# A graph network layer: be2 written into each tile's bank by ScalarE, and the triangle of equal pairs made by VectorE

## The diff under test

ScalarE copies be2, held in a row tile of its own, into the bank of each tile from the third on (`put_be2`), once the message two tiles earlier has been read from that bank; TensorE's first matmul of the tile then adds to what the bank holds, and the matmul with be2 is left out. The first two tiles keep it. ScalarE's copy of the pairs and GpSimd's triangle become one multiplication on VectorE, from the bank with the triangle `later`. The scratch tile of `read_found` has two places in place of four.

```diff
+    SEEDED = 2
+        be2_row = sb("be2_row", [P, H])
-            scrap, found = eb("scrap", [RP, J, P]), eb("found", [RP, RT])
+            scrap, found = eb("scrap", [RP, 2, P]), eb("found", [RP, RT])
...
# GpSimd
-            def earlier_only(n):
-                pool.wait_ge(s["same_hi_copied"], n + 1)
-                pairs = same_hi[:, n % 2, :, :]
-                nc.gpsimd.affine_select(out=pairs, in_=pairs, compare_op=ALU.is_gt, fill=0.0, base=0,
-                                        pattern=[[0, J], [1, RP]], channel_multiplier=-1
-                                        ).then_inc(s["same_hi_ready"], 1)
...
# ScalarE
+            def put_be2(n):
+                if SEEDED <= n < RT:
+                    act.wait_ge(s["msg_ready"], n - 1)
+                    nc.scalar.activation(z_bank[n % 2][0:RP, :], be2_row[0:RP, :], ACT.Copy).then_inc(s["z_seeded"], 1)
...
-            def copy_pairs(n):
-                act.wait_ge(s["pairs_mm"], n + 1)
-                need(act, "find_mm", n - 1)
-                nc.scalar.activation(same_hi[:, n % 2, :, :], pairs_bank(), ACT.Copy).then_inc(s["same_hi_copied"], 1)
...
                 if more:
                     split_attr(m + 1)
+                put_be2(tick_of(m, 1))
...
                 base_step(tick_of(m, 0))
+                put_be2(tick_of(m, 2))
                 if more:
                     hidden(m + 1, 0)
                     hidden(m + 1, 1)
                 if sort_slot(m, 1) is not None:
                     after_sort_slot(sort_slot(m, 1))
                 base_step(tick_of(m, 1))
+                put_be2(tick_of(m, 3))
                 if more:
                     hidden(m + 1, 2)
                     hidden(m + 1, 3)
                 if sort_slot(m, 2) is not None:
                     after_sort_slot(sort_slot(m, 2))
                 base_step(tick_of(m, 2))
+                put_be2(tick_of(m + 1, 0))
...
# TensorE, layer2
-                need(pe, "msg_ready", n - 1)
+                seeded = n >= SEEDED
+                need(pe, "z_seeded", n + 1 - SEEDED)
...
-                    pe.matmul(bank, hi[:, k, :], we2_lo[:, k, :], start=(k == 0), stop=False)
-                    pe.matmul(bank, hi[:, k, :], we2_hi[:, k, :], start=False, stop=False)
+                    pe.matmul(bank, hi[:, k, :], we2_lo[:, k, :], start=(k == 0 and not seeded), stop=False,
+                              skip_group_check=seeded)
+                    pe.matmul(bank, hi[:, k, :], we2_hi[:, k, :], start=False, stop=False, skip_group_check=seeded)
...
-                    pe.matmul(bank, lo[:, k, :], we2_hi[:, k, :], start=False, stop=False)
-                if n:
+                    mm = pe.matmul(bank, lo[:, k, :], we2_hi[:, k, :], start=False, stop=(k == C - 1 and seeded),
+                                   skip_group_check=seeded)
+                if seeded:
+                    mm.then_inc(s["ef_mm"], 1)
+                elif n:
                     layer2_bias(n)
...
# VectorE
+            def earlier_only(n):
+                dve.wait_ge(s["pairs_mm"], n + 1)
+                need(dve, "find_mm", n - 1)
+                nc.vector.tensor_tensor(same_hi[:, n % 2, :, :], pairs_bank(),
+                                        later[0:RP, 0:RP].unsqueeze(1).broadcast_to([RP, J, RP]), ALU.mult
+                                        ).then_inc(s["same_hi_ready"], 1)
+
             def after_sort_slot(n):
+                if n < ROUNDS:
+                    earlier_only(n)
                 if n:
                     read_found(n - 1)
```

More of the change, by code:

```diff
@@ L140, in gnn_kernel @@
         wn1_hi, wn1_lo = sb("wn1_hi", [P, C, H], F32R), sb("wn1_lo", [P, C, H], F32R)
-        be2_raw, be2_hi, be2_lo = (rows[:, 3, n, :] for n in range(3))
+        be2_hi, be2_lo = (rows[:, 3, n, :] for n in range(2))
         we1_raw = rows[:, 3, 3, :]
@@ L149, in gnn_kernel @@
             "numbers_ready pool_const ones_copied ident_copied we_hi we_hi_pool we_lo wn2_high wn2_low wn1_high wn1_low "
-            "be2_high be2_split be2_ready mid_split mid_low row_mm row_ready "
+            "be2_high be2_split be2_ready z_seeded mid_split mid_low row_mm row_ready "
             "bn2_halved parts one_hots vals_ready total_mm up_to_ready total_copied below_mm below_ready start_ready "
             "total_T_mm touched_ready base_index_ready "
-            "hi_T_mm hi_T_ready hi_T_bf_ready pairs_mm same_hi_copied same_hi_ready places_mm start_of_ready "
+            "hi_T_mm hi_T_ready hi_T_bf_ready pairs_mm same_hi_ready places_mm start_of_ready "
             "find_mm found_done pos_ready pos_parts is_tile_ready is_slot_ready spread_ready index_mm "
@@ L329, in _ @@
             sp.dma_start(src_int[:, :], src.rearrange("(p t) -> p t", t=RT)).then_inc(s["src_in"], 16)
-            sp.dma_start(be2_raw, be2.rearrange("(o h) -> o h", o=1).broadcast_to([P, H])
+            sp.dma_start(be2_row[:, :], be2.rearrange("(o h) -> o h", o=1).broadcast_to([P, H])
                          ).then_inc(s["be2_in"], 16)
@@ L468, in _ @@
                 for j in range(J):
-                    n = sort_slot(m, j - 1) if j else sort_slot(m - 1, J - 1)
-                    if n is not None and n < ROUNDS:
-                        earlier_only(n)
                     tick = tick_of(m, j)
@@ L584, in after_sort_slot @@
                     copy_places(n)
-                    copy_pairs(n)
                 if n + 1 < ROUNDS:
@@ L638, in _ @@
             act.wait_ge(s["be2_in"], 16)
-            nc.scalar.activation(be2_hi.bitcast(F32R), be2_raw, ACT.Copy).then_inc(s["be2_high"], 1)
+            nc.scalar.activation(be2_hi.bitcast(F32R), be2_row[:, :], ACT.Copy).then_inc(s["be2_high"], 1)
             act.wait_ge(s["bn1_in"], 16)
@@ L818, in pairs @@
                 pe.wait_ge(s["hi_T_bf_ready"], n + 1)
-                need(pe, "same_hi_copied", n)
+                need(pe, "same_hi_ready", n)
                 for k in range(J):
@@ L1054, in read_found @@
                     t = J * n + k
-                    need(dve, "found_done", t - 3)
+                    need(dve, "found_done", t - 1)
                     nc.vector.scalar_tensor_tensor(
-                        out=scrap[:, k, :], in0=s_bank[3][0:RP, P * k:P * k + P], scalar=1.0, in1=is_lo[:, t, :],
+                        out=scrap[:, k % 2, :], in0=s_bank[3][0:RP, P * k:P * k + P], scalar=1.0, in1=is_lo[:, t, :],
                         op0=ALU.mult, op1=ALU.mult, accum_out=found[:, t:t + 1]).then_inc(s["found_done"], 1)
@@ L1194, in _ @@
             dve.wait_ge(s["pool_const"], 8)
-            nc.vector.tensor_tensor(be2_lo, be2_raw, be2_hi, ALU.subtract).then_inc(s["be2_split"], 1)
+            nc.vector.tensor_tensor(be2_lo, be2_row[:, :], be2_hi, ALU.subtract).then_inc(s["be2_split"], 1)
             dve.wait_ge(s["be2_split"], 1)
```

## The program it belongs to

```python
edge_feature = silu(edge_rbf @ We1 + be1) @ We2 + be2      # 5000 x 512
msg = edge_feature * x[col]
agg = segment_sum(msg, row, num_segments=N_NODES)          # 10000 x 512
y = x + (silu(agg @ Wn1 + bn1) @ Wn2 + bn2)
out = layernorm(x + y)
```

## The kernel as it stood

| | us |
|---|---|
| median of 3 runs | 468.98 (466.64 to 470.01) |
| the profiled execution: its own time | 469.16 |
| its span in the profile | 467.3 |
| TensorE busy | 428.6 (92%) |
| VectorE busy | 355.6 (76%) |
| ScalarE busy | 293.8 (63%) |
| GpSimd busy | 289.4 (62%) |

### Its profile

One profiled execution on the slowest core, in us unless ns is written; L12 is line 12 of the kernel. 1 busy time (PEld: TensorE's weight loads), 2 busy tenths in 40 slices (PEclk: granted clock), 3 DMA queues, 4 the chain that ended last, 5 costly groups with the idle time before them and its releaser, 6 DMA issues.

```text
span 467.3 us, 6585 instructions
## 1 busy us (share of the span) xinstructions
PE 428.6 (92%) x2123; PEld 346.5 (74%) x2123; DVE 355.6 (76%) x842; ACT 293.8 (63%) x537; POOL 289.4 (62%) x270
## 2 busy tenths in 40 slices
PE   6999999979999999559799999999999999999960
PEld 5777878858887778348688888888888888878840
DVE  5985768866999997743979797978878796968460
ACT  7343566847567676723295868677786868685720
POOL 6884767888888865445047474747474748462651
PEclk9999999989999999959999999999999999999995
DMA  6586357799979999379965656564746443211110
GB/s 206 166 233 189 107 186 226 201 336 293 283 237 302 341 305 324 105 244 417 395 244 169 211 170 218 161 228 147 249 145 208 133 151 128 86 73 55 64 59 36
DMA packets 45559, 93.82 MB, mean 201 GB/s; under 512 B 16574, under 2 KB 19902, under 8 KB 42708
## 3 DMA queue, kind: packets, MB, share of 16 engines
q0 software_dynamic: 27024, 44.60, 30.8%
q1 hardware_dynamic: 18082, 48.77, 30.5%
q10 hardware_dynamic: 418, 0.02, 0.1%
HBM read 57.98 MB, written 40.96 MB: 212 GB/s over the span
## 4 chain that ended last, share of the span: by engine, by line
PE 49%; DMA 2%; DVE 1%; issue 1%; POOL 1%; ACT 1%; POOLq 0%; SPq 0%; DVEq 0%
PE y_bank L948 7%; PE y_bank L947 7%; PE y_bank L952 7%; PE z_bank L980 5%; PE z_bank L985 5%; PE z_bank L981 5%; PE s_bank L936 4%; PE s_bank L980 2%; PE s_bank L981 2%; PE s_bank L985 2%; DMA msg_rows<-rows,pos_int 1%; DMA msgs<-msg_rows 1%; POOL out_rows L508 1%; DVE base L1075 1%; PE y_bank L959 1%
## 5 line engine op out<-in xcount | busy, mean ns | idle before, releaser
L1016 DVE TENSOR_TENSOR act_lo<-silu,act_hi 128x500 fp32r<-128x500 f32 (+2 forms) x80 | 54.2, 690 | 50.9 <-ACT silu L697 43.2
L769 PE MATMUL z_bank<-we_lo,act_hi 128*125 128x512 f32 x160 | 65.8, 411 | 0.9 <-DVE rows L1043 0.9
L430 POOL DMA_INDIRECT msg_rows<-rows,pos_int x40 | 54.5, 1363 | 17.9 <-DVE rows L1043 9.3
L391 POOL DMA_INDIRECT rows<-in_x,dst_int x40 | 55.1, 1378 | 16.0 <-issue 10.3
L770 PE MATMUL z_bank<-we_hi,act_hi 128*125 128x512 f32 x160 | 64.2, 401 | 0.0
L617 ACT ACTIVATE base<-base,base_shift,base_rstd 128x512 f32<-128x512 f32 (+1 forms) x79 | 59.4, 813 | 4.8 <-DVE base_shift L1128 4.8
L455 POOL TENSOR_TENSOR base_rstd<-base_var,minus_half 128x4 f32<-128x4 f32 x20 | 21.7, 1086 | 63.1 <-DVE base_var L1123 63.0
L685 ACT ACTIVATE act_hi<-agg_T 128x512 fp32r<-128x512 f32 (+1 forms) x40 | 24.9, 622 | 54.8 <-DVE agg_T L1311 54.8
L561 ACT ACTIVATE act_hi<-y_bank,be_col 128x500 fp32r<-128x500 f32 x40 | 27.2, 679 | 51.2 <-PE y_bank L757 45.6
L947 PE MATMUL y_bank<-act_hi,wn_lo 128*128 128x512 f32 (+1 forms) x144 | 56.2, 390 | 0.0
L948 PE MATMUL y_bank<-act_hi,wn_hi 128*128 128x512 f32 (+1 forms) x144 | 56.2, 390 | 0.0
(11 more groups left out here) (204 smaller groups left out, 1065.1 us busy)
## 6 DMA issues: line engine op xcount, KB each, us to landing
base<-in_x SPq DMA_DIRECT2D x19, 1024.0 KB, 8.0
out_rows<-base SPq DMA_DIRECT2D x11, 1024.0 KB, 9.7
msgs<-msg_rows SPq DMA_DIRECT2D x8, 1024.0 KB, 10.2
attr<-in_edge_attr SPq DMA_DIRECT2D x10, 250.0 KB, 8.0
base<-in_L_gnn_We SPq DMA_DIRECT2D x4, 256.0 KB, 4.5
base<-in_L_gnn_Wn SPq DMA_DIRECT2D x1, 1024.0 KB, 5.2
msgs<-in_L_gnn_Wn SPq DMA_DIRECT2D x1, 1024.0 KB, 17.3
msgs<-msg_rows SPq DMA_DIRECT2D x4, 256.0 KB, 4.3
```

What stands on the lines that cost most here:

```text
L391: pool.indirect_dma_start(out=rows[0:RP, xd_slot(m), j, :], out_offset=None, in_=x, in_offset=bass.IndirectOffsetOnAxis(ap=dst_int[:, J * ...
L430: pool.indirect_dma_start(out=msg_rows[:, :], in_=rows[0:RP, xd_slot(m), j, :], in_offset=None, out_offset=bass.IndirectOffsetOnAxis(ap=po ...
L769: pe.matmul(bank, hi[:, k, :], we2_lo[:, k, :], start=(k == 0), stop=False)
L1016: nc.vector.tensor_tensor(target, whole, high.bitcast(F32), ALU.subtract).then_inc(s[name], 1)
```

## Timing with the edit

New time over old: 0.9864, so faster.

The changed kernel took 462.46 us (median of 4 runs, 460.08 to 463.64) against 469.5 us for the kernel before: a ratio of 0.9864, 95% interval 0.9816 to 0.9911. In a second sitting it took 458.99 us against 467.9: ratio 0.9797, interval 0.9756 to 0.9838. The forecast was 463.5 us.

What follows compares the result with a forecast made beforehand. The prediction took the edge stage, up to about 190 us, to be bound by TensorE. 469 us less 8.7 for 38 matmuls plus 3 for waits, with nothing for the triangle, gave about 463.5 us, range 457 to 472.

Steps and rivals of the forecast that it cites:

- 8.7 us of matmuls gained: Edge stage, TensorE: 38 tiles each lose one matmul with be2 and get back 0.23 us, all on the path.
- 3 us of waits given back: TensorE waits a few tenths to 1 us for ScalarE's be2 write in one or two of four tiles, rounds without sort step.
- GpSimd's triangle costs nothing here.: Edge stage: taking the triangle off GpSimd gains no time; VectorE takes it over, about 7 us, and has room.
- two stretches in which TensorE had no idle time: Edge stage before the change: TensorE busy 40.0 of 40 us in both, clock 0.99 and 1.00, so TensorE bounds it.
- The matmul's price: Each be2 matmul on TensorE is worth 0.23 us, the distance to the next matmul, though its record lasts 0.39 us.
- The way to the other side: In-order ScalarE writes be2 1 to 2 us late; nine rounds lose about 18 us, time about 478 us; slower 0.23.

## Looking back

### Why the forecast time was right, and one of its terms wrong

The forecast was 463.5 us, from 8.7 us of matmuls gained, 3 us of waits given back, and nothing for the triangle. In the first sitting the time came out 1 us below it, but by two errors that cancel, which is luck: the triangle was worth 3.9 us, and be2 on top of it 2.4 us in place of 5.7 (ratio to the kernel before 0.9916 with the triangle alone moved and 0.9864 with both; the two intervals overlap). In the second sitting (0.9797) be2 would be worth 5.6 us, as forecast; there the gain, 8.9 us, is close to the forecast's 5.7 with the triangle's 3.9 added, nothing cancels, and the time lies 4.5 us below the forecast. So be2's worth is known only to within these two.

**The main cause.** TensorE sets the time of the edge stage, and the change took two things from it. The first is a wait for GpSimd's triangle: with the triangle alone moved to VectorE the kernel took 463.98 us against 468.46, a gain of 0.84% out of 1.36% in the first sitting and 2.03% in the second. The second is the 38 matmuls with be2, less the waits for the writes: with be2 alone moved the kernel took 465.87 us against 468.46, a gain of 0.45%. The two by themselves add up to 1.29%.

**The step that failed: "GpSimd's triangle costs nothing here."** It was taken from two stretches in which TensorE had no idle time, and both begin after its longest idle time in the stage. The slices of the kernel before showed the place: TensorE's 7 and its clock's 8 in the ninth. GpSimd, ScalarE's copies of the pairs and TensorE's wait in the kernel before, in order of time:

```profile
90.11 0.58 ACT L580 ACTIVATE same_hi<-s_bank 125x500 bf16<-125x500 f32 x1
91.43 1.30 POOL L391 DMA_INDIRECT rows<-in_x,dst_int  x1 [0.30 <-issue]
93.04 1.22 POOL L391 DMA_INDIRECT rows<-in_x,dst_int  x1 [0.30 <-issue]
94.56 1.69 POOL L430 DMA_INDIRECT msg_rows<-rows,pos_int  x1 [0.30 <-issue]
96.55 1.19 POOL L430 DMA_INDIRECT msg_rows<-rows,pos_int  x1 [0.31 <-issue]
98.05 1.23 POOL L391 DMA_INDIRECT rows<-in_x,dst_int  x1 [0.30 <-issue]
99.58 1.22 POOL L391 DMA_INDIRECT rows<-in_x,dst_int  x1 [0.30 <-issue]
...
100.82 0.65 POOL L421 TENSOR_SCALAR_AFFINE_SELECT same_hi<-same_hi 125x500 bf16<-125x500 bf16 x1
...
101.57 0.30 PE L832 MATMUL s_bank<-start_of,is_hi_T 80*125 80x128 f32 x1 [2.98 <-issue]
```

The triangle takes 0.65 us and its input lay ready at 90.7 us. It stood behind six gathers and scatters, each 1.2 to 1.7 us, began at 100.82 us, and TensorE waited for it. The Trainium skill's page "PSUM — Partial Sum Buffer", section "Engine vs sequencer instructions", calls the queues of ScalarE, VectorE and GpSimd strict FIFO; the trace agrees, with those 10 us.

The idle time then cost a second time. Busy us of the engines in the stretches before, in and after it in the kernel before, and the granted clock (third number from the end):

```profile
96.00:98.50 2.50, 2.50 (x17) 1.89 (x15) 2.45 (x6) 1.55 (x3) 1.89 (x3) 1.00 1.00 342
98.60:101.50 2.90, 0.00 (x0) 0.00 (x0) 0.37 (x3) 1.68 (x4) 2.58 (x4) 1.00 1.03 361
102.50:105.90 3.40, 3.40 (x11) 2.70 (x10) 2.68 (x13) 1.99 (x5) 2.88 (x2) 0.51 1.02 334
106.00:109.00 3.00, 3.00 (x14) 2.39 (x13) 0.77 (x2) 0.91 (x2) 2.43 (x2) 1.00 0.93 284
```

After 2.98 us without a matmul the clock was at 0.51, the lower of its two levels (1.2 GHz), and eight matmuls of a tile came in 3.48 us (102.49 to 105.97) in place of 1.84 (8 x 0.23): 1.64 us more. 2.98 + 1.64 is 4.6 us; from 96.1 us to the last hidden chunk but one of the stage the kernel with the triangle alone moved took 74.0 us (96.12 to 170.17) and the kernel before 78.8 (96.07 to 174.90). The page "TensorE: Matmul & The Clock Gate" of the Trainium skill, section "What's actually happening", gives the same two levels.

With one triangle made earlier and nothing moved to VectorE, the wait went to the next find (3.74 us) and the kernel took 470.86 us against 467.9. So it was GpSimd's lateness, and not one badly placed instruction; with all ten triangles taken away TensorE no longer waited for GpSimd. VectorE paid ten operations of 0.67 us for it, and TensorE had no wait for them.

**The matmul's price was right where the sort runs.** The forecast took 0.23 us for each matmul, the distance to the next one, not the 0.39 us of its record. With the triangle alone moved, 15 tiles with their chunks and sort rounds took 69.15 us (64.82 to 133.97); with be2 moved as well, 65.47 us (64.56 to 130.03). That is 3.68 us, 0.25 us a tile. The page "Perfetto Trace Analysis" of the Trainium skill, section "Identifying the Most-Contended Engine", says that the busy share of matmuls is not a good measure of how close a kernel is to the roofline, as TensorE's instructions are pipelined; the trace agrees that they are, with records of 0.39 us that begin 0.23 us apart.

**The waits given back were right in place, and their size changed from one execution to the next.** The forecast expected them in rounds without a sort step, at the write behind hidden chunks and the normalization, 3 us in all. In the changed kernel TensorE's weight load waited for the bank with be2 at these tiles of that part of the stage:

```profile
140.51 0.18 PEld L767 LDWEIGHTS z_bank<-we_lo,act_hi 128*125 128x125 f32 x1 [1.33 <-ACT z_bank L563]
156.49 0.18 PEld L767 LDWEIGHTS z_bank<-we_lo,act_hi 128*125 128x125 f32 x1 [1.57 <-ACT z_bank L563]
...
176.10 0.18 PEld L767 LDWEIGHTS z_bank<-we_lo,act_hi 128*125 128x125 f32 x1 [1.05 <-ACT z_bank L563]
179.56 0.18 PEld L767 LDWEIGHTS z_bank<-we_lo,act_hi 128*125 128x125 f32 x1 [0.84 <-ACT z_bank L563]
```

The first two are the first tile of a round, behind ScalarE's order, as forecast: nine tiles that should have gained 2.1 us took 36.78 us (130.03 to 166.81) against 36.20 with the triangle alone (133.97 to 170.17), so that about 2.7 us were given back there. Two more waits, of 1.75 and 0.43 us, stood ahead of the sort, at 21.07 and 28.40 us. The last two lines were not in the forecast. There VectorE, in its order, waited for loads of nodes, and so made its messages late, on which the writes wait:

```profile
171.58 0.69 DVE L1086 SCALAR_TENSOR_TENSOR base<-base,row_half 128x512 f32<-128x512 f32 x1 [3.12 <-DMA base<-in_x]
182.74 0.69 DVE L1086 SCALAR_TENSOR_TENSOR base<-base,row_half 128x512 f32<-128x512 f32 x1 [2.84 <-DMA base<-in_x]
```

The kernel before has no such wait in that part. From the last hidden chunk but one to the last message's scatter this profile took 21.5 us (166.81 to 188.35), 2.6 us more than before (174.90 to 193.87). In the second profile of the same kernel VectorE waited 1.01 us for a load there, the stretch took 18.4 us, and the span was 459.0 us against 461.9; that is about the difference between the two profiles. In the kernel that leaves out be2 from the third tile on the loads were late too (2.68 and 3.64 us), so the writes are not needed for it. A faster stage that moves the same bytes may bring them, but no run here varied the loads, and why they come late in some executions stays open.

Part of what be2 seems to lack lies ahead of its first write. In both profiles of the changed kernel most matmuls of the first four hidden chunks began 0.42 us apart, with the triangle alone moved 0.23 us apart from 6.5 us on. That is about the pitch at the lower clock behind the idle time, but no lower clock is on record there, and the reason is not shown. The second layer of the first tile so began at 12.09 and 11.82 us in place of 10.38. The kernel with one write moved, whose program is the same up to there, began it at 10.98 us, so it changes between executions; whether the change has a part in it is open. From that point to the scatter of the last message it took 183.5 us before, 178.8 with the triangle alone, and 176.3 and 173.6 in the two profiles of the whole change. Counted so, the triangle brought 4.7 us and be2 another 2.5 or 5.2, against 5.7 forecast.

**The way to the other side**, 1 to 2 us late in two tiles of every round, 478 us, did not come about: between 28.4 and 140.5 us, where the rounds have sort steps, no tile waited for its write.

### What to carry to other kernels

A short operation on an engine with a long queue in order costs not its 0.65 us but the queue ahead of it: look for the time between its input's end and its own start before calling it free, and look through the whole stage for idle time, since two full stretches don't vouch for the third. A wait that the profile puts down to "issue" may be a semaphore's; see what on another engine ended 0.1 us earlier. Moving one instruction ahead in a late queue only moved the wait here (from 2.98 us at one find to 3.74 at the next); where the engine itself is late, the work has to leave it, and a part measured by itself tells which half of a change earned the time.

### What the hardware showed that was not expected

The clock fell after 2.98 us without a matmul, to 0.51 in the 3.4 us read behind it; a wait of 3.0 us cost 4.6 us. TensorE's next matmul came 0.10 us after the end of GpSimd's operation, in all three places where it waited for one (101.47 to 101.57, 101.13 to 101.23, 111.73 to 111.83 us).
